# Another order for the slot rows of a mixture, and the biases of two gate/up tiles spread by TensorE

**Profile.** The page is one execution under the profiler, slowest core; times in us unless marked ns, Lnnn a source line. Parts: engine busy times, 40 slices in busy tenths (PEclk is TensorE's granted clock), DMA queues, the critical chain, the costliest instruction groups (busy, mean ns, idle before and its releaser), DMA issues.

```text
span 130.4 us, 2227 instructions; the slowest of 8 cores (128.7 to 130.4 us)
## 1 busy us (share of the span) xinstructions
PE 118.3 (91%) x829; PEld 83.6 (64%) x829; DVE 78.9 (61%) x218; ACT 72.3 (55%) x168; POOL 15.8 (12%) x28
## 2 busy tenths in 40 slices
PE   6968999999998799699999999899997989979992
PEld 2316688533986554579733899389983657468992
DVE  0187778299625665389689825664525896648321
ACT  3025496855550415788695770178682548158960
POOL 0068000000001402700000001230005000200000
PEclk9999999999999999999999999999999999999999
DMA  3999999999999800059700000000000000000001
GB/s 86 222 299 326 330 313 335 360 315 367 318 349 330 290 28 0 0 188 302 319 0 0 0 5 0 5 0 5 0 3 0 0 5 0 5 5 0 0 0 40
DMA packets 2748, 16.79 MB, mean 129 GB/s; under 512 B 304, under 2 KB 816, under 8 KB 2096
## 3 DMA queue, kind: packets, MB, share of 16 engines
q1 hardware_dynamic: 2160, 13.60, 32.2%
q0 software_dynamic: 144, 2.62, 5.7%
q10 hardware_dynamic: 432, 0.40, 1.0%
HBM read 16.49 MB, written 0.13 MB: 127 GB/s over the span
## 4 chain that ended last, share of the span: by engine, by line
PE 66%; DVE 13%; ACT 9%; DMA 4%; POOL 3%; issue 3%; POOLq 0%; DVEq 0%; ACTq 0%
PE ps L569 13%; PE ps L447 11%; PE ps L341 9%; PE ps L475 6%; PE ps L413 5%; PE ps L487 5%; DMA gate_up<-in_slot_embeds 4%; PE ps L389 3%; ACT gate_up L693 3%; PE ps L609 3%; PE ps L595 3%; ACT silu_out L823 2%; PE ps L433 1%; DVE slot_stat L933 1%; PE ps L347 1%
## 5 line engine op out<-in xcount | busy, mean ns | idle before, releaser
L347 PE MATMUL ps<-zeros 128*128 128x512 bf16 x66 | 18.5, 414 | 2.0 <-DVE zeros L986 1.2
L447 PE MATMUL ps<-w_gate,slots_t 128*64 128x512 f32 x64 | 14.2, 595 | 0.0
L1026 DVE SCALAR_TENSOR_TENSOR gate_up<-ps,rz_s,w_gate 128x512 f32<-128x512 f32 x16 | 11.6, 746 | 3.8 <-PE ps L447 3.5
L569 PE MATMUL ps<-act_hi,ffw_hi 128*128 128x256 f32 x64 | 12.3, 293 | 0.6 <-ACT act_hi L827 0.6
L347 PEld LDWEIGHTS ps<-zeros 128*128 128x128 bf16 x66 | 6.5, 105 | 9.4 <-issue 2.7
L569 PE MATMUL ps<-act_lo,ffw_hi 128*128 128x256 f32 x64 | 11.0, 279 | 0.0
L341 PE MATMUL ps<-first,gate_up 128*128 128x128 f32 x72 | 10.5, 277 | 0.3 <-ACT gate_up L693 0.2
L1132 DVE TENSOR_TENSOR act_lo<-act_whole,act_hi 128x256 fp32r<-128x256 f32 x16 | 6.8, 423 | 6.3 <-ACT act_whole L842 5.6
L569 PEld LDWEIGHTS ps<-act_hi,ffw_hi 128*128 128x128 f32 x64 | 9.5, 188 | 1.6 <-ACT act_hi L827 1.0
L341 PEld LDWEIGHTS ps<-first,gate_up 128*128 128x128 f32 x72 | 8.2, 141 | 3.3 <-DVE gate_up L1033 1.6
L447 PEld LDWEIGHTS ps<-w_gate,slots_t 128*64 128x64 f32 x64 | 4.4, 137 | 8.3 <-issue 8.0
(11 more groups left out here) (174 smaller groups left out, 211.6 us busy)
## 6 DMA issues: line engine op xcount, KB each, us to landing
w_gate<-in_w_gate SPq DMA_DIRECT2D x8, 768.0 KB, 15.8
ffw<-in_ffw SPq DMA_DIRECT2D x1, 2816.0 KB, 36.7
w_down<-in_w_down SPq DMA_DIRECT2D x2, 1280.0 KB, 26.3
ffw_hi<-in_ffw POOLq DMA_DIRECT2D x1, 2560.0 KB, 11.3
late<-in_late SPq DMA_DIRECT2D x1, 1186.0 KB, 30.9
gate_up<-in_slot_embeds SPq DMA_DIRECT2D x2, 256.0 KB, 6.2
first<-in_first ACTq DMA_DIRECT2D x1, 194.5 KB, 5.5
norm_rows<-in_norm_rows ACTq DMA_DIRECT2D x1, 128.0 KB, 7.4
```

Of the source, the lines that this page charges most:

```text
L347: pe.matmul(ps[:, bank, :], zeros[:, 0:P], zeros[:], start=True, stop=True, skip_group_check=True)
L447: mm = pe.matmul(ps[e * SLOTS:e * SLOTS + SLOTS, GATE_BANK[t % len(GATE_BANK)], :], slots_t[:, t * P + e * SLOTS:t * P + e * SLOTS + SLOTS ...
L569: return pe.matmul(ps[:, 4 * layer + o, 0:SEQ], w[:, at:at + P], view(part[:, layer, k, :]), start=k == 0 and part is act_hi, stop=k == HK ...
L1026: dve.scalar_tensor_tensor(gate_up[:, t, :], ps[:, GATE_BANK[t % len(GATE_BANK)], :], rz_s[:, t:t + 1], w_gate[:, t, 2 * GW:], ALU.mult, A ...
```

**Starting point.**

| what | us |
| --- | --- |
| time, median of 3 (lowest, highest) | 132.66 (132.18, 132.72) |
| the profiled execution: its own time | 132.19 |
| its span, slowest core (all cores) | 130.4 (128.7 to 130.4) |
| TensorE busy | 118.3 (91%) |
| VectorE busy | 78.9 (61%) |
| ScalarE busy | 72.3 (55%) |
| GpSimd busy | 15.8 (12%) |

**Reference program.**

```python
x = x + 0.5 * mixture(layernorm(x))          # "m0", where the change acts
x = x + linear_attention(layernorm(x))       # "la"
x = x + 0.5 * mixture(layernorm(x))          # "m1"
x = x + 0.5 * ffn(layernorm(x))              # "f0"
x = x + favor_attention(layernorm(x))        # "fa"
x = x + 0.5 * ffn(layernorm(x))              # "f1"

def mixture(x):                              # E, S, F = 16, 64, 256
    x = layernorm(x, norm_g, norm_b)
    se = layernorm(slot_embeds, slot_g, slot_b) * scale
    logits = einsum('bnd,esd->bnes', x, se)
    dispatch = softmax(logits, axis=1)                       # over the tokens
    combine = softmax(logits.reshape(b, n, -1), axis=-1)     # over all slots
    slots = einsum('bnd,bnes->besd', x, dispatch)
    gate = gelu(einsum('besd,edf->besf', slots, Wg) + bg)
    up = einsum('besd,edf->besf', slots, Wu) + bu
    eout = einsum('besf,efo->beso', gate * up, Wd) + bd
    return einsum('bns,bso->bno', combine, eout)
```

**Change tried.**

- The slot rows are turned two tiles to a bank (banks 2, 3, 6, 7), and ScalarE evicts all four pairs; VectorE evicts none.
- The second half is turned between the third and the fourth logits matmul, not ahead of the third bank.
- VectorE normalises its two rows of the second half straight from mean and deviation (subtract, multiply), and GpSimd's affine of the tokens waits for them.
- Of the last two gate/up tiles only the weights are transferred (512 KB each, not 768). Their biases come as four rows of 512; TensorE spreads each row over 64 partitions by a matmul with a column of the identity, behind the wait for the token variances; ScalarE and VectorE copy the two banks to where the biases stood.
- The rows of the token gain and bias move from ScalarE's DMA queue to SyncE's, behind the first gate/up tile.
- The warm matmuls in this stretch are 1, 1 in place of 4, 3, 2, 3.

```diff
-SLOT_BANK = (2, 3)
+SLOT_BANK = (2, 3, 6, 7)
+SPREAD = 2
+SPREAD_BANK = (6, 7)
-WARM = {"start": 14, "landed": 5, "variance": 4, "turned": 3, "slots": 2, ...}
+WARM = {"start": 14, "landed": 5, "variance": 1, "turned": 1, "slots": 1, ...}
...
+        bias_rows = sb("bias_rows", [2 * SPREAD, 2 * FE])
...
-            for t in range(ST):
+            for t in range(ST - SPREAD):
                 sp.dma_start(w_gate[:, t, :], ins["w_gate"][t]).then_inc(sem(f"ld_gate{t}"), 16)
+                if t == 0:
+                    sp.dma_start(norm_rows[:], ins["norm_rows"]).then_inc(sem("ld_rows"), 16)
+            for t in range(ST - SPREAD, ST):
+                sp.dma_start(w_gate[:, t, 0:2 * GW], ins["w_last"][t - ST + SPREAD]).then_inc(sem(f"ld_gate{t}"), 16)
...
                     pool.wait_ge(sem("ld_rows"), 16)
+                    pool.wait_ge(sem("slot_normV1"), len(rows_of(1, "V")))
...
-                    mm = turn(ps[:, SLOT_BANK[h], half(j)], slot_rows[:, h * SH + j, :])
-                mm.then_inc(sem("slot_turned"), 1)
+                    mm = turn(ps[:, SLOT_BANK[2 * h + j // 2], half(j % 2)], slot_rows[:, h * SH + j, :])
+                    if j % 2:
+                        mm.then_inc(sem("slot_turned"), 1)
...
                     pe.wait_ge(sem("m0_var"), PER)
-                    keep_clock(0, WARM["variance"])
+                    pe.wait_ge(sem("ld_bias"), 16)
+                    for n in range(SPREAD):
+                        for e in range(2):
+                            row = 2 * n + e
+                            mm = pe.matmul(ps[e * SLOTS:e * SLOTS + SLOTS, SPREAD_BANK[n], :], ident[0:2 * SPREAD, row:row + 1].broadcast_to([2 * SPREAD, SLOTS]),
+                                           bias_rows[:], start=True, stop=True)
+                        mm.then_inc(sem("slot_turned"), 1)
+                        keep_clock(0, WARM["variance"] if n == 0 else 0)
                     turn_tokens(st, TURN_BANK[st])
                     turn_slot_rows(0)
-                    keep_clock(7, WARM["turned"])
+                    keep_clock(0, WARM["turned"])
...
-                        if k == 2:
-                            keep_clock(7, WARM["slots"])
-                            turn_slot_rows(1)
-                            keep_clock(7, WARM["turned"])
-                        pe.wait_ge(sem("slot_t"), k // 2 + 1)
+                        pe.wait_ge(sem("slot_t"), k + 1)
...
+                        if st == "m0" and t == 3:
+                            pe.wait_ge(sem("copies"), 2)
+                            pe.wait_ge(sem("front_const"), 4)
+                            turn_slot_rows(1)
...
-                    act.dma_start(norm_rows[:], ins["norm_rows"]).then_inc(sem("ld_rows"), 16)
+                    act.dma_start(bias_rows[:], ins["bias_rows"]).then_inc(sem("ld_bias"), 16)
...
-                def slots_turned_out(h):
-                    act.wait_ge(sem("slot_turned"), h + 1)
-                    act.activation(slot_t[:, h * 512:h * 512 + 512], ps[:, SLOT_BANK[h], :], ACT.Identity,
+                def slots_turned_out(k):
+                    act.wait_ge(sem("slot_turned"), SPREAD + k + 1)
+                    act.activation(slot_t[:, k * 256:k * 256 + 256], ps[:, SLOT_BANK[k], 0:256], ACT.Identity,
                                    bias=slot_col[:, 1:2], scale=slot_col[:, 0:1]).then_inc(sem("slot_t"), 1)
...
                     slots_turned_out(0)
+                    slots_turned_out(1)
+                    act.copy(w_gate[:, ST - 2, 2 * GW:], ps[:, SPREAD_BANK[0], :]).then_inc(sem("copies"), 1)
                     slot_norms(1)
+                    slots_turned_out(2)
+                    slots_turned_out(3)
...
-                dve.wait_ge(sem("slot_shift"), h + 1)
+                dve.wait_ge(sem("slot_rstd"), h + 1)
                 for t in rows_of(h, "V"):
-                    dve.tensor_scalar(slot_rows[:, t, :], slot_rows[:, t, :], slot_r[:, 1, t:t + 1], slot_stat[:, t, 0:1], ALU.mult, ALU.add)\
+                    dve.tensor_scalar(slot_rows[:, t, :], slot_rows[:, t, :], slot_stat[:, t, 0:1], slot_r[:, 1, t:t + 1], ALU.subtract, ALU.mult)\
...
                     token_out(st, 1)
+                    dve.wait_ge(sem("slot_turned"), 2)
+                    dve.tensor_copy(w_gate[:, ST - 1, 2 * GW:], ps[:, SPREAD_BANK[1], :]).then_inc(sem("front_const"), 1)
                     slot_shift(1)
                     slot_norms(1)
-                    logit_maximum(st, 0)
-                    slots_turned_out(1)
-                    for k in range(1, BANKS_L):
+                    for k in range(BANKS_L):
                         logit_maximum(st, k)
```

More of the change, by code:

```diff
@@ L70 @@
 TURN_BANK = {"m0": (4, 5), "m1": (4, 5), "f0": (7, 5), "fa": (6, 7), "f1": (6, 7)}
-WARM = {"start": 14, "landed": 5, "variance": 4, "turned": 3, "slots": 2, "m0": 3, "la_features": 2, "la_kv": 2, "la_sums": 3, "m1": 10, "f0": 4, "fa_sums": 3, "fa": 8}
+WARM = {"start": 14, "landed": 5, "variance": 1, "turned": 1, "slots": 1, "m0": 3, "la_features": 2, "la_kv": 2, "la_sums": 3, "m1": 10, "f0": 4, "fa_sums": 3, "fa": 8}
 STAGES = ("m0", "la", "m1", "f0", "fa", "f1")
@@ L359, in turn_slot_rows @@
                     pe.wait_ge(sem(f"slot_norm{who}{h}"), ROWS_BY[h][:j + 1].count(who))
-                    mm = turn(ps[:, SLOT_BANK[h], half(j)], slot_rows[:, h * SH + j, :])
-                mm.then_inc(sem("slot_turned"), 1)
+                    mm = turn(ps[:, SLOT_BANK[2 * h + j // 2], half(j % 2)], slot_rows[:, h * SH + j, :])
+                    if j % 2:
+                        mm.then_inc(sem("slot_turned"), 1)
             def moe_tensor(st):
                 if st == "m0":
-                    pe.wait_ge(sem("zeros"), 1)
+                    pe.wait_ge(sem("front_const"), 1)
                     keep_clock(0, WARM["start"])
@@ L428, in moe_tensor @@
                 pe.wait_ge(*reached(f"{st}_negmax_n", 1))
-                if st == "m0":
-                    pe.wait_ge(sem("ident_r"), 1)
                 for k in range(BANKS_L):
@@ L709, in moe_scalar @@
                     act.dma_start(first[:], ins["first"]).then_inc(sem("ld_first"), 16)
-                    act.dma_start(norm_rows[:], ins["norm_rows"]).then_inc(sem("ld_rows"), 16)
+                    act.dma_start(bias_rows[:], ins["bias_rows"]).then_inc(sem("ld_bias"), 16)
                     act.preload_act_table(ACT.Exp)
                     act.wait_ge(sem("ld_first"), 16)
-                    act.copy(ident_r[:], ident).then_inc(sem("ident_r"), 1)
+                    act.copy(ident_r[:], ident).then_inc(sem("copies"), 1)
                 def slot_norms(h):
@@ L734, in moe_scalar @@
                     tokens_out(0)
-                    act.wait_ge(sem("slot_col"), 2)
+                    act.wait_ge(sem("front_const"), 3)
                     slots_turned_out(0)
+                    slots_turned_out(1)
+                    act.copy(w_gate[:, ST - 2, 2 * GW:], ps[:, SPREAD_BANK[0], :]).then_inc(sem("copies"), 1)
                     slot_norms(1)
+                    slots_turned_out(2)
+                    slots_turned_out(3)
                 else:
@@ L941, in slot_moments @@
                 dve.tensor_scalar(slot_r[:, 0, cut], slot_stat[:, cut, 1], LN_EPS, None, ALU.add).then_inc(sem("slot_var"), 1)
[L943 to L947, removed]
             def token_out(st, i):
@@ L967, in slot_shift @@
                 dve.wait_ge(sem("slot_rstd"), h + 1)
-                cut = slice(h * SH, h * SH + SH)
+                cut = slice(h * SH + ROWS_BY[h].count("V"), h * SH + SH)
                 dve.scalar_tensor_tensor(slot_stat[:, cut, 0], slot_stat[:, cut, 0], -1.0, slot_r[:, 1, cut], ALU.mult, ALU.mult)\
@@ L974, in slot_columns @@
                 for k, name in enumerate(("slot_g", "slot_b")):
-                    dve.tensor_tensor(slot_col[:, k:k + 1], early_col(name), early_col("scale"), ALU.mult).then_inc(sem("slot_col"), 1)
+                    dve.tensor_tensor(slot_col[:, k:k + 1], early_col(name), early_col("scale"), ALU.mult).then_inc(sem("front_const"), 1)
             def low_half_maximum(u):
@@ L985, in moe_vector @@
                 if st == "m0":
-                    dve.memset(zeros[:], 0.0).then_inc(sem("zeros"), 1)
+                    dve.memset(zeros[:], 0.0).then_inc(sem("front_const"), 1)
                     slot_statistics(0)
@@ L1261, in arrange @@
         "w_gate": np.concatenate([by_pair(np.concatenate([a["L0_ffn_Wg"], a["L0_ffn_Wu"]], 2)), by_slot(a["L0_ffn_bg"]), by_slot(a["L0_ffn_bu"])], 2),
+        "bias_rows": np.concatenate([a["L0_ffn_bg"], a["L0_ffn_bu"]], 1)[EXPERTS - 2 * SPREAD:],
         "w_down": np.concatenate([by_pair(a["L0_ffn_Wd"].reshape(EXPERTS, 2, P, D).transpose(0, 2, 1, 3).reshape(EXPERTS, P, 2 * D)),
@@ L1266, in arrange @@
     }
+    got["w_last"] = got["w_gate"][ST - SPREAD:, :, 0:2 * GW]
+    got["w_gate"] = got["w_gate"][0:ST - SPREAD]
     return {k: np.ascontiguousarray(v) for k, v in got.items()}
```

**Estimate beforehand.** It took the first mixture to be bound by a relay of TensorE, ScalarE and VectorE up to the third bank's exponential, then TensorE without a gap. That exponential 0.9 us earlier gave 132.66 - 0.9 = 131.75 us, range 130.9 to 132.8.

**After the run.** New time over old: 1.0109, so slower.

The changed kernel took 133.94 us (median of 4; 133.03 to 134.41) against 132.48 us of the kernel before beside it (132.18 to 132.72): ratio 1.0109, 95% interval [1.0067, 1.0151]. It is slower by 1.1%, outside the range. The profiled execution took 133.58 us, with a span of 131.8. In the first four experiments about half of the executions, of the kernel before too, ran with a lower granted clock on one die or both (0.81 to 0.89 on the slowest core), so the times given for those four, and for the kernel before beside them, are those of the other executions alone.

What follows compares the result with a forecast made beforehand.

Steps and rivals of the forecast that it cites:

- The restructured front gives 0.9 us: First mixture: earlier evictions of the second half of the slot rows start the third exponential at 16.6, not 17.51 us.
- The bias matmuls put the token transposes 0.5 us later: Ahead of the token transposes: four bias matmuls (1.76 us), fewer warm ones; transposes begin near 10.3, not 9.83 us.
- the prediction's terms: ScalarE up to 14.75 us: token eviction 0.46, evictions 0.47 each, bias copy 0.60, slot rows 0.88, turn 0.25, evictions 0.94.
- The clock holds: Front: the sum counted four bias matmuls as 1.76 us and no loss of clock; slower had 0.14.
- its strongest way to be wrong: TensorE idle from 11 to 14.5 us, granted clock falls, matmuls behind at half speed: about 134 us; slower in all 0.14.
- Weights do not take the gain: Second half of the down weights: 512 KB less ahead brings it 1.5 us earlier, so DMA keeps the 0.9 us gain.

Runs made afterwards that it cites:

- the first four experiments: Changed kernel: full-size zero matmuls for bias matmuls, 131.48, 131.73 us; more warm matmuls, 133.49, 133.52; bias rows early, 133.33, 133.38. Kernel before, fewer warm matmuls: 135.83, 136.63.

**Why the prediction was wrong.**

**The main cause.** The kernel is slower, and not 0.9 us faster, because TensorE's granted clock falls from 1.0 (2.4 GHz) to 0.5 (1.2 GHz) for about 3.4 us, somewhere between 10.8 and 16.3 us. In the profiled execution this struck four cores, among them the three whose slot embeddings land last and which so end last, and it costs such a core about 1.5 us. With full-size matmuls on zeros in place of the bias matmuls, and every transfer and wait kept, no core fell and the kernel took 131.5 and 131.7 us against 132.8 to 133.0 of the kernel before. With the bias matmuls taken over 128 rows in place of 4, same number and length, the kernel took 132.37 us, ratio to the kernel before 1.0012 [0.9977, 1.0047]: in eight of ten executions every core kept its clock, while in all twelve executions counted with the matmuls of 4 rows (the changed kernel and three variants of it) at least one core's mean clock was 0.987 or lower. Four of these twelve were traced, and each had a fall in the front.

**The restructured front gives 0.9 us: right.** The prediction added up ScalarE's chain to a third exponential 0.9 us earlier. The stretch from the first slot statistics to the first gate/up matmul took 18.2 us before on cores 1, 3 and 7, whose slot embeddings landed last; in two variants of the changed kernel (five more warm matmuls; bias rows issued early) such cores took 17.31 to 17.33 where they kept their clock.

**The bias matmuls put the token transposes 0.5 us later: too little, and not the same on every core.** On the slowest core the time from the token variances to the first token eviction was 2.92 us in place of 2.11, so 0.8: a pair of bias matmuls holds TensorE for 1.0 us, not the 0.88 taken from the gate/up matmuls. Part of this came back further on: in the variant with 128 rows ScalarE's chain from the token eviction to the first exponential took 3.8 us (core 6), where the prediction's terms add up to 4.1. So the 0.9 us came out right with two terms off in opposite directions. On cores whose slot embeddings land early TensorE was still at work on the warm matmuls of the start; there the bias matmuls came on top of a queue that had been hidden, and the whole stretch grew by 0.3 to 0.8 us (cores 0, 2 and 4). Those cores do not end last, so it cost nothing.

**The clock holds: this is the step that failed.** The sum priced the front at full clock. It counted four bias matmuls as 1.76 us of TensorE's time and as nothing else, and gave slower a chance of only 0.14. What the runs showed in its place is a fall to half clock that costs a late core 1.5 us, more than the 0.9 us of the front.

The prediction did name a fall of the clock, with about 134 us, as its strongest way to be wrong, and 133.94 us were measured; that the number came so close is in part luck. The way there was not the one named. The named one was that ten fewer warm matmuls leave TensorE idle while ScalarE works, and that the run of matmuls behind goes at half speed. In the trace of the slowest core TensorE was busier ahead of the fall (0.87, 1.00 and 1.00 of the microseconds from 9 to 12) than in the kernel before, which did not fall (0.53, 1.00 and 0.62), and what went at half speed were the logits and the turns of the second half; the gate/up matmuls began at 25.7 us at full clock. A variant with the old numbers of warm matmuls, busy without a break from 9 us on, still fell on one core, with the bias matmuls of 4 rows in it. The 134 us also hold about 0.8 us of another kind, told below.

The missing warm matmuls count as well: the kernel before with only those cut had three cores fall (TensorE busy 0.21, 1.00 and 0.19 of the microseconds from 9 to 12 on one of them). So both matter here, fewer warm matmuls and matmuls of 4 rows. Why matmuls of 4 rows do less for the clock than the same ones of 128 is not shown.

The Trainium skill, "TensorE: Matmul & The Clock Gate", section "Part 1: The HAM clock gate", says that the throttled state is the default and that "activity releases the throttle"; in this case's traces the clock had two levels, 1.0 and 0.50, but the busy time alone does not tell which front falls. Its section "HAM oscillation — how this bites in real kernels" puts falls down to idle gaps; on the slowest core of the changed kernel no gap from 7.1 us to the fall is over 0.9 us, and the kernel before sat idle longer there, so the rows do not bear out gaps as the reason for this fall.

**What a fall costs.** In one run of the changed kernel with five more warm matmuls, two cores whose slot embeddings landed late kept the clock and took 17.31 and 17.33 us for the stretch, two fell and took 18.82 and 18.79: 1.5 us each. So gain and fall leave +0.6 us, which is near what the variants with falls and few other changes showed (133.3 to 133.5 us against 132.8 to 133.0). In the profiled pair of before and after the slowest cores differ by 1.4 us: -0.9 for the front, +1.5 for the fall, +0.8 because the slot rows were in use at 6.84 us and not at 6.02.

**What stays open.** Whether the +0.8 has to do with the change. The kernel before with fewer warm matmuls, whose transfers are the old ones, also had slot rows as late as 6.88 us, so no link is shown. In two of the four timed executions the slowest core had a mean clock of 0.974, twice the loss of 0.987, which would be a second fall; it was not traced. Nor was the place of the falls in the two slower executions with 128 rows.

**Weights do not take the gain: right.** On the slowest cores the second half of the down weights landed at 34.0 us (issued at 8.5, 25.5 later) in place of 35.4, near the 1.5 us forecast, and the chain has no transfer behind the slot rows. On cores that start early this even pays: core 0 of the kernel before took 9.2 us from the first gate/up matmul to the first down matmul, against 8.3 in the changed kernel.

**What to carry to other kernels.**

Useful work that replaces warm matmuls must be judged by whether it keeps the clock, not by how long it keeps TensorE busy: here a core lost clock in all twelve executions counted with matmuls of 4 rows, and in two of ten with the same ones padded with zeros to 128 rows, at the same 1.07 us a pair. Look at the granted clock of every core, for the fall strikes some cores and not others (4 of 8 in the profiled execution), and the core that ends last sets the time. Bringing in small operands ahead of the need comes next: in the padded variant seven cores waited for 8 KB, and its slowest cores took 130.2 us against 129.7 on the one that did not wait.

**What the runs showed of the hardware.**

- A fall from 1.00 to 0.50 in the front lasted 3.4 us (on each of the twelve cores traced with one) and cost 1.2 to 1.6 us of a stretch of 17.3 in the changed kernel and two variants. It struck some cores and spared others with the same program and nearly the same start.
- The matmuls of the start ran 0.43 us apart at first and about 0.22 later (changed kernel, core 0), while the granted clock of the profile read 1.00 for both. The slower rate at the start is thus not in the row of the granted clock; the matmuls' own spacing shows it.
- Changing nothing but the number of warm matmuls brought a pause of TensorE at one place, a different one each time (1.0 to 2.4 us at 80 to 86 us on seven cores of the kernel before; 1.3 to 1.8 us at 113 to 117 us on all eight of the changed kernel), that the profile puts down to nothing. In the second case the instruction queue moved 2 packets between 112 and 119 us. The cause was not tried, but a total over such a run is not the price of the edit.
- An 8 KB transfer issued by GpSimd at the start of the kernel took 6.3 us to land (core 0 of the variant with the bias rows issued early), about as long as the 194 KB of tokens beside it (5.5 us).
